# Zero matmuls in the last layer of a windowed-attention kernel, and another order of its weight loads

**Profiler page.** How to read it: one execution, slowest core, us unless ns; L and a number is a source line. 1 busy time by engine, 2 the same in 40 slices (tenths; PEclk the granted TensorE clock), 3 DMA queues, 4 the chain that set the end, 5 groups by cost and what they waited for, 6 DMA issues and landing times.

```text
span 322.1 us, 10369 instructions; the slowest of 8 cores (312.3 to 322.1 us)
## 1 busy us (share of the span) xinstructions
PE 250.6 (78%) x4442; PEld 163.4 (51%) x4442; DVE 204.4 (63%) x414; ACT 185.5 (58%) x363; POOL 132.2 (41%) x110
## 2 busy tenths in 40 slices
PE   7836968798397895886879689796986878865895
PEld 2634531366264562662737438265463646634784
DVE  2789135978158749559687674954859475696322
ACT  3431723675248567377775756657567565872353
POOL 3380003999023903905619180390634418270000
PEclk9955595998578999799999978797799989989555
DMA  6994000002400022005220502205022002200000
GB/s 156 333 290 149 2 0 1 3 4 70 130 0 3 4 68 69 4 2 197 69 70 2 197 4 68 71 2 197 2 69 70 2 2 64 75 3 4 2 0 12
DMA packets 13948, 19.89 MB, mean 62 GB/s; under 512 B 1680, under 2 KB 10448, under 8 KB 13776
## 3 DMA queue, kind: packets, MB, share of 16 engines
q1 hardware_dynamic: 13904, 19.24, 19.4%
HBM read 19.14 MB, written 0.10 MB: 60 GB/s over the span
## 4 chain that ended last, share of the span: by engine, by line
PE 51%; DVE 18%; ACT 14%; issue 11%; POOL 3%; DMA 2%; SPq 0%; DVEq 0%; ACTq 0%; POOLq 0%
PE ps L682 17%; PE ps L763 8%; PE ps L750 6%; PE ps L699 5%; PE ps L794 4%; DVE xmax L1075 3%; ACT qkT L944 2%; ACT L969 2%; PE ps L723 2%; DMA mask_u<-mask 2%; DVE gelu L1253 2%; DVE k_grp L1050 2%; DVE xs L1260 2%; PE ps L621 2%; PE ps L810 2%
## 5 line engine op out<-in xcount | busy, mean ns | idle before, releaser
L519 POOL TENSOR_TENSOR by_cos<-raw,rot_cos 128x512 f32<-128x512 f32 x41 | 51.9, 1280 | 143.5 <-ACT raw L905 143.3
L682 PE MATMUL ps<-w_qkv,xs 128*32 128x512 f32 (+1 forms) x656 | 75.5, 566 | 18.0 <-DVE xs L1260 10.3
L528 POOL TENSOR_TENSOR by_sin<-by_sin,by_cos 128x512 f32<-128x512 f32 x41 | 51.7, 1277 | 1.9 <-POOL by_cos L519 0.5
L682 PEld LDWEIGHTS ps<-w_qkv,xs 128*32 128x32 f32 x656 | 18.7, 115 | 51.2 <-issue 33.5
L905 ACT COPY raw<-ps 128x512 f32<-128x512 f32 x41 | 23.9, 583 | 31.6 <-PE ps L682 31.3
L1185 DVE TENSOR_TENSOR by_sin<-by_sin,ps 128x512 f32<-128x512 f32 x41 | 26.8, 684 | 12.5 <-ACT ps L934 11.2
L944 ACT COPY qkT<-ps 128x512 f32<-128x512 f32 x41 | 23.3, 587 | 19.6 <-PE ps L699 19.6
L763 PEld LDWEIGHTS ps<-by_cos,w_o 128*128 128x128 f32 x208 | 30.8, 234 | 7.0 <-issue 6.9
L763 PE MATMUL ps<-by_cos,w_o 128*128 128x96 f32 (+2 forms) x208 | 32.8, 323 | 1.4 <-ACT by_cos L957 1.2
L1176 DVE TENSOR_TENSOR by_sin<-ps,rot_sin 128x512 f32<-128x512 f32 x41 | 28.0, 682 | 7.1 <-ACT raw L905 6.9
L750 PEld LDWEIGHTS ps<-raw,v_row 32*64 32x64 f32 x1664 | 20.8, 143 | 21.7 <-issue 11.6
(11 more groups left out here) (122 smaller groups left out, 383.9 us busy)
## 6 DMA issues: line engine op xcount, KB each, us to landing
w_qkv<-Wqkv SPq DMA_DIRECT2D x18, 512.0 KB, 7.0
w_o<-Wo SPq DMA_DIRECT2D x6, 512.0 KB, 4.0
in_c<-pack_c SPq DMA_DIRECT2D x1, 2048.0 KB, 13.0
w<-W SPq DMA_DIRECT2D x6, 341.0 KB, 3.2
w<-W SPq DMA_DIRECT2D x6, 192.0 KB, 3.1
in_w<-pack_w SPq DMA_DIRECT2D x1, 640.0 KB, 6.7
in_a<-pack_a SPq DMA_DIRECT2D x1, 320.0 KB, 3.7
in_b<-pack_b SPq DMA_DIRECT2D x1, 135.0 KB, 7.0
```

Of the source, the lines that this page charges most:

```text
L519: nc.gpsimd.tensor_tensor(by_cos[:, slot].rearrange("p (k h d) -> p k h d", k=2, d=HDIM), raw[:, slot].rearrange("p (k h d) -> p k h d", k ...
L528: nc.gpsimd.tensor_tensor(by_sin[:, slot], by_sin[:, slot], by_cos[:, slot], ALU.add).then_inc(rot_done.sem, 1)
L682: mm = nc.tensor.matmul(ps[WIN * q:WIN * q + WIN, FILL[n % 2], width * i:width * i + width], xs[:, WIN * slot:WIN * slot + WIN], weights[: ...
```

**Timings so far.**

| what | value |
|---|---|
| time, median of 3 (lowest to highest) | 324.21 us (322.87 to 326.93) |
| the profiled execution's own time | 324.16 us |
| its span, slowest core (core 5); all cores | 322.1 us; 312.3 to 322.1 us |
| mean granted TensorE clock, by core | 0.843 to 0.875 |
| PE, DVE, ACT, POOL busy | 250.6, 204.4, 185.5, 132.2 us |
| chain that ended last | PE 51%, DVE 18%, ACT 14%, issue 11%, POOL 3%, DMA 2% |
| PE clock in 40 slices, tenths | 9955595998578999799999978797799989989555 |
| w_qkv loads | 18 of 512 KB, 7.0 us to landing |

**Computes.**

```python
x = x + tanh(g_xattn[0]) * xattn(layernorm(x), ctx, ctx, mask, ...)
h = layernorm(x)
for i in range(6):                        # DEPTH
    h = attn_layer(shift_tokens(h), Wqkv[i], q_scale[i], k_scale[i], Wo[i]) + h
    h = ffn_layer(shift_tokens(h), ln_g[i], ln_b[i], W1[i], b1[i], W2[i], b2[i]) + h
x = x + tanh(g_ffn[0]) * h

def attn_layer(x, Wqkv, qs, ksc, Wo):     # 16 heads of 64, windows of 32 tokens
    q, k, v = split(x @ Wqkv, 3, -1)      # each window sees itself and the one before
    q, k = rotary(l2norm(q) * qs), rotary(l2norm(k) * ksc)
    return merge_heads(local_attention(q, k, v)) @ Wo

def ffn_layer(x, g, bln, W1, b1, W2, b2): # inner width 341
    xn = (x - mean) / sqrt(var + 1e-05) * g + bln
    a, gate = split(xn @ W1 + b1, 2, -1)
    return a * gelu(gate) @ W2 + b2
```

**Modification.** Ahead of five stages of the last layer, for both groups, TensorE multiplies zeros into a bank of PSUM that nothing reads any more; and in the load loop the next layer's projection weights come after this layer's output and FFN weights.

```diff
--- before.py
+++ after.py
@@ -43,6 +43,8 @@
 CARRY = 2 * WIN
 STORED = SEQ - CARRY
 WARM_UPS = 10
+
+ZEROS_LAST = {"out_project": 3, "centre": 2, "variance": 1, "gate": 4, "down": 2}
 
 A_X, A_C, A_ID, A_END = 0, TILES * DIM, 2 * TILES * DIM, 2 * TILES * DIM + P
 B_WQ, B_WK = 0, GROUPS * P
@@ -461,10 +463,10 @@
             load_ffn(0)
             load_qkv(1)
             for layer in range(1, DEPTH):
+                load_out(layer)
+                load_ffn(layer)
                 if layer + 1 < DEPTH:
                     load_qkv(layer + 1)
-                load_out(layer)
-                load_ffn(layer)
             sp.wait_ge(fin_done, 2)
             sp.dma_start(out[0:P - CARRY, :], x_out[CARRY:P, 0, :]).then_inc(stored, 16)
             sp.wait_ge(fin_done, 4)
@@ -639,6 +641,10 @@
                 pe.wait_ge(xattT_out, t + 1)
                 nc.tensor.matmul(ps[:, TAIL[t], P:2 * P], x_attT[:, t, :], in_w[:, B_WXO:B_WXO + DIM], start=True, stop=True)\
                     .then_inc(xy_mm, 1)
+
+            def stay_warm(n):
+                for _ in range(n):
+                    nc.tensor.matmul(ps[:, FILL[0], :], still[:, 0:P], still[:], start=True, stop=True)
 
             def cross_turn(t):
                 pe.wait_ge(x2n, t + 1)
@@ -754,9 +760,17 @@
                                                       tile_position=(WIN * q, HDIM * odd))
                 mm.then_inc(pv_mm.sem, 1)
 
+            def last_layer_zeros(name, at):
+
+                if at[0] == DEPTH - 1:
+                    if name == "out_project":
+                        wait(pe, v_copied, SEQUENCE[-1])
+                    stay_warm(ZEROS_LAST[name])
+
             def out_project(at, _):
 
                 lo, n = tokens(at)
+                last_layer_zeros("out_project", at)
                 pe.wait_ge(out_loaded, 16 * (at[0] + 1))
                 wait(pe, attT_out, at)
                 for a in range(2 * QUARTERS):
@@ -768,6 +782,7 @@
 
                 layer, g = at
                 lo, n = tokens(at)
+                last_layer_zeros("centre", at)
                 wait(pe, x1_done, at)
                 if ASKED.get((layer, g - 1)):
                     wait(pe, x1_done, (layer, g - 1))
@@ -780,6 +795,7 @@
 
             def variance(at, _):
                 n = tokens(at)[1]
+                last_layer_zeros("variance", at)
                 wait(pe, squared_x1, at)
                 nc.tensor.matmul(ps[:, ATT[SET[at]][0], T_VAR:T_VAR + n], mean[:], centred2[:, SET[at], 0:n], start=True, stop=True)\
                     .then_inc(var_mm.sem, 1)
@@ -787,6 +803,8 @@
             def gate_or_up(at, up):
 
                 lo, n = tokens(at)
+                if not up:
+                    last_layer_zeros("gate", at)
                 wait(pe, ffnin_done, at)
                 pe.wait_ge(w1_loaded, 16 * (at[0] + 1))
                 for j, (f0, fs) in enumerate(CHUNKS):
@@ -803,6 +821,7 @@
 
             def down(at, _):
                 lo, n = tokens(at)
+                last_layer_zeros("down", at)
                 wait_users(DOWN, ORDER["down"][PLACE["down"][at, 0]])
                 pe.wait_ge(w2_loaded, 16 * (at[0] + 1))
                 for j, (f0, fs) in enumerate(CHUNKS):
```

**Outcome.** Run time went up by 0.71%.

The changed kernel takes 325.32 us (median of 20 runs, 323.44 to 330.83) against 324.22 us for the kernel before in as many: the ratio is 1.0071, with a 95% interval of 1.0041 to 1.0101. It is slower, by about 2 us, and well inside 2%. The ratio is taken from the fast runs alone, without those in which cores ran longer at a lower clock; the profiled run of the kernel before counts as one of the latter, but its time (324.16 us) is that of the median and its two halves of the chip are alike (317.4 and 318.3 us).

What follows compares the result with a forecast made beforehand. The last layer's serial TensorE chain at half clock was the target: 7 less 2 gives 5 us gained where zeros hold the clock, otherwise 5 to 7 lost; the slowest core sets the time, so about 2 gained, 322 us, range 317 to 327.

Steps and rivals of the forecast that it cites:

- The way to be slower that the forecast named: Last layer's chain: the clock falls before the first zero, zeros don't raise it, each takes 0.45 us; kernel 329 us.
- The moved loads should be worth nothing: Load loop: layer 4's projection weights, issued after w_2 at 242.83 us, land in 7 us, before first use at 262.58.
- 7 us given back by the higher clock: Last chain from 296 us on: all its matmuls, scaled by 1.8, would give back about 7 us at full clock.
- 2 us that the zeros themselves take: Last layer: seven zeros without a wait to hide in and some of the last gate's four cost about 2 us at full clock.
- The doubt whether the slowest core would profit: Last layer: some cores already regain full clock and the slowest sets the time, so only about 2 us gained is expected.
- the forecast's own 1.8: Last chain: half-clock over full-clock time, from output projection 3.62 against 2.00 us and gate and up 2.66 against 1.46.
- 5 to 7: Last layer: us lost at half clock to seven unhidden zeros and some of the last gate's four, at 0.45 us each.

**Why the prediction was wrong.**

The forecast was 322 us, 2 us faster; 325.32 us was measured, 1.1 us above the median of before and 0.7% by the ratio. It lies in the stated range, on the other side of the kernel before. The way to be slower that the forecast named, zeros running at the lower clock for 329 us, is not what happened.

- **The step that failed: "The moved loads should be worth nothing".** The forecast put the other order of the weight loads at nothing. It asked only whether the projection weights would land before their first use. They do: issued at 241.77 us on the slowest core, 7.5 us to landing, first read at 266.43 us. It did not ask what else the DMA engines carry at that moment. The main cause of the slowdown is that the 1.5 MB load, issued some 5 us ahead of the attention-times-values stage, is in flight when TensorE needs its next block of instructions there. The 16,384-byte instruction packet then starts 1.84 us after TensorE has run dry on the slowest core, where in the kernel before it started 1.06 us ahead of that, and the idle gap grows from 1.32 to 4.06 us. With the order of the loads changed alone the kernel took 328.25 us against 324.31, 3.9 us more; the idle gap at one instruction of layer 4 is 1.3 to 1.9 us over the cores before and 2.1 to 4.3 us there. With the zero matmuls and of the four loads only the last one moved, only that gap grew, to 2.7 to 4.6 us. With the four loads cut to a sixteenth of their bytes, at their new places, the kernel took 317.73 us, and with the full loads held back behind that stage 319.97 us, with gaps at that instruction of at most 1.7 us in both.
- **The second part of that cost is the clock.** After the gap of 4.06 us the granted clock is 0.50 in the next 4 us, and the output projection of layer 4 that follows took 3.73 us, against 2.00 us at full clock. It ran above 2.6 us on all eight cores with the order of the loads changed alone, on seven with the whole change, on four of the kernel before, and on two with the loads held back. From 75 to 25 us ahead of the end, the cores spend 9.9 us at the lower level before, 15.1 with the order alone and 14.1 after.
- **A gain that was missed too.** In the kernel before, the load for layer 2 already did the same damage near 80 us: a gap of 4.89 us on the slowest core. The change moves that load away, and the output projections of layer 0 end 3.2 us sooner, in the mean over the cores. Three new collisions outweigh it.
- **The zeros: right in mechanism, undersized.** The forecast took 7 us given back by the higher clock, less 2 us that the zeros themselves take, on a core where they hold the clock, and allowed about 2 us on the whole, as some cores regain the clock without them. With the zeros alone the kernel took 320.21 us against 324.31: 4.1 us, or 2.1 to 5.7 by the interval of the ratio; in the last layer itself 2.8 us in the mean over the cores. The 2 us spent were right, as the nine zeros on the slowest core's chain of waits show 2.05 us. The doubt whether the slowest core would profit was wrong: with zeros the clock was 1.00 on it from 302 to 314 us, where it was 0.50 to the end before. Two terms were loosely added up, and neither decides the outcome: TensorE's pieces of the last chain from 296 us on come to 18.6 us, and scaled by the forecast's own 1.8 they give back 8.3 us, not 7; and eleven zeros at 0.45 us are 4.9 us, where it had 5 to 7.

Shown: that the bytes in flight at that moment make the stall, that the place of the load decides, and that at the instruction of layer 4 TensorE resumes 2.2 to 2.7 us after its instruction packet starts, on every core with or without the change, so that what the stall grew by is the packet's late start. Argued only: that the instruction packet queues behind the load's packets inside the DMA engines. It is not slower once started (0.90 us against 0.91), which fits that, but no run here tells a full engine from a busy memory. Open as well is the size: against the kernel before, the whole change cost 0.7% in one measurement and 2.1% in another, while the product of its two parts measured alone is 0.998.

**What to carry to other kernels.**

A load that is off the critical path by its data is not free. Ask what runs while its bytes fly: where an engine executes hundreds of tiny instructions, its own instruction blocks come by DMA too (one packet of 16,384 bytes at each stall here), and idle time marked "issue" in the middle of such a run, always at the same instruction, is the sign. Put large loads behind such a stage: held back so, the same loads left the kernel at 319.97 us, where it took 325.32 with them ahead of it. Two changes made together, of which one gains 4 us and the other costs 4 us, look like a change that does nothing: time them apart.

**What the runs showed of the hardware.**

- A bare instruction fetch costs this kernel time even with the DMA engines idle: 1.3 to 1.9 us at the same instruction of layer 4 in the kernel before, with 0.01 of the DMA engines busy from 248 to 252 us on core 5, where it was 1.32 us, and still 1.06 us on the slowest core with the loads cut down.
- A busy TensorE is not enough to bring the clock back. In the kernel before, PE is busy 6.00 of 6 us (302 to 308 us on core 5) with float32 matmuls of 96 columns and less, and the clock is 0.50; on core 5 it was there for 24.8 of the last 25 us. On other cores it rose in the same work, as on core 7, where it is 0.87 in that window. With 24 matmuls of 512 columns of bfloat16 zeros among the same work, the time at the lower level in the last 25 us fell from 18.7 to 5.3 us in the mean over the cores. Which property of the zeros does it was not tested. The Trainium skill, page "TensorE: Matmul & The Clock Gate", section "Part 1: The HAM clock gate", gives two states, 1.2 GHz cold and 2.4 GHz busy; the two levels agree with these rows, while "busy" by the profile's share was not enough here.
